# A five-layer graph network on one core: row products folded into the left projection of the graph convolutions, row sums taken as by-products

## The chip, the cores and the metric

The kernel runs on one core of one Trainium2 chip. The metric is the time of one execution on the device, in microseconds (us). The engines are named as the profile names them: PE is TensorE (matmuls), PEld its weight loads, DVE is VectorE, ACT is ScalarE, POOL is GpSimd, and SP issues the DMAs. SBUF is the working memory, PSUM the eight banks into which PE writes.

## The reference

`x` holds 64 graphs of 128 nodes with 384 features, `adj` a 128x128 adjacency for each graph. Four layers follow each other, each one `x = layernorm(x + layer(x))`. Layers 0 and 2 are attention with 12 heads. Layers 1 and 3 are graph convolutions; layer 1 consists of two of them, and only the second is added to the input of the layer and normalised. One graph convolution is, with `h` a graph's 128x384 rows:

```python
u = jnp.einsum('bid,bjd->bij', h, h) / temper          # products of rows
a = jax.nn.softmax(u, axis=-1)
delta = a * adjacency_matrix
attn = delta / (jnp.sum(delta, axis=-1, keepdims=True) + 1e-10)
hl, hs, hr = h @ wl.T + b_l, h @ ws.T + b_s, h @ wr.T + b_r
ctx = (attn * upper) @ hl + diag_a[..., None] * hs + (attn * lower) @ hr
mean, var = ctx.mean(-1, keepdims=True), ctx.var(-1, keepdims=True)
o = relu((ctx - mean) / jnp.sqrt(var + LN_EPS) * g + beta)
```

## The kernel before

The program is written engine by engine. Each engine has one queue in the order of the code, and semaphores join them. There are five phases: attention (phase 0), convolution without residual (1), convolution with residual and normalisation (2), attention (3), convolution with residual and normalisation (4). A phase runs over 32 pairs of graphs, g = 0 and g = 1 of a pair `I`; each engine has a `step` for one pair, run by `run_pairs`. A phase's results go to DRAM and come back in the next one.

To keep float32 accuracy at the speed of the chip's faster float format (fp32r), a matmul is made of three: hi times hi, hi times lo, lo times hi, where `hi` is a copy in fp32r (ACT writes it) and `lo` the rest (POOL or DVE writes it). A plain float32 matmul is issued as two instructions, each of which the profile shows.

One step of a convolution in the old order, with the lines of the profile:

- PE: products of rows of both graphs, plain float32 on `hT` (L562, 12 instructions); three projections of g = 0 (left, right, self: 27 matmuls, L580); transposes of `delta` (L587); three projections of g = 1 (27, L580); context of g = 0 in fp32r (6, L608); transposes of the next pair's rows (6, L366); context of g = 1 in plain float32 (4, L598 and L599).
- ACT: two exponentials `u_exp` (L774); `side_hi` of the left side (L795); the self bias times the diagonal, twice (L782); `side_hi` of the right side; self sides times the diagonal (L790); `dT_hi` (L799); in phase 1 the relu (L807); then `hT` and `xT_hi` of the next pair (L765, L767).
- DVE: the maximum of `u` for the softmax and its bias (L1105, L1112); `delta` and its sum (L1125); its diagonal (L1133); denominators (L1136); sides plus bias (L1158); masks (L1165); `dT_lo` (L1170); context plus self side (L1046), its statistics (L1051, L1057), centring and gain (L1062), scale and shift (L1071), relu and residual (L1081), statistics of the result (L853, L860), normalised result `y_out` (L867).
- POOL: `xT_lo` (L1380), `side_lo` (L1392), adding the self bias (L1387), and the small chains for the reciprocal square roots (L1358, L1360, L1363; L1251, L1254).

DVE, ACT and POOL close pair I-1 (statistics, normalisation, store) inside the step of pair I; `closed_by` says which. In the profile many of these tiles are called `score` and `prob`, since the convolution reuses the rooms of the attention's tiles.

## Time and profile before

| | us |
|---|---|
| median of 3 runs | 2722.49 (2721.98 to 2723.7) |
| profiled execution | 2727.75 |
| its span, first to last instruction | 2726.0 |
| phase 1, pair after pair, us a pair | 14.05 |
| phases 2 and 4, us a pair | 15.38 and 15.17 |

The span is what the profile covers; 1.75 us of the profiled execution lie outside it. Busy times are of one engine each, and an instruction of PE overlaps the next one, so that the distance from start to start is what a matmul costs, not its duration. Times in a timeline are us from the start of the span.

### The profile page before, as it was taken

How to read it: one execution, taken by the hardware profiler on the slowest of the kernel's cores; microseconds unless marked ns; L12 is line 12 of the kernel's file. 1: busy time of each engine (PE TensorE's matmuls, PEld its weight loads, DVE VectorE, ACT ScalarE, POOL GpSimd, SP SyncE). 2: the span in 40 equal slices, each digit the busy share in tenths (PEclk: the TensorE clock that was granted, in tenths of full speed). 3: DMA queues.
4: the chain of work that ended last, by engine and by line, in shares of the span. 5: the costliest groups of instructions: out<-in, count | busy, mean ns of one | idle time of the engine just before them, and what ended most of it. 6: DMA issues, size and time to landing. Idle time of an engine off the chain costs nothing.

```text
span 2726.0 us, 72772 instructions
## 1 busy us (share of the span) xinstructions
PE 2615.0 (96%) x21504; PEld 2412.2 (88%) x21504; DVE 2392.4 (88%) x5552; ACT 1503.7 (55%) x5201; POOL 1575.0 (58%) x2123
## 2 busy tenths in 40 slices
PE   7999999989999999999999899999999999999997
PEld 6999999979999999988888888989988988888887
DVE  5888888877777778999999999999999989999999
ACT  5777777765444444433334367666676653333433
POOL 2444444446555656666666556656656666666665
PEclk9999999999999999999999999999999999999999
DMA  4222222213212123222232221121122122222222
GB/s 130 66 77 77 77 69 69 74 61 113 67 62 67 62 67 116 88 79 94 77 96 77 91 92 58 58 77 58 58 67 67 58 73 77 93 80 89 84 85 65
DMA packets 177939, 210.98 MB, mean 77 GB/s; under 512 B 13776, under 2 KB 177872, under 8 KB 177872
## 3 DMA queue, kind: packets, MB, share of 16 engines
q1 hardware_dynamic: 177872, 210.16, 24.5%
q8 instruction: 33, 0.54, 0.1%
q14 instruction: 34, 0.28, 0.0%
HBM read 147.20 MB, written 62.91 MB: 77 GB/s over the span
## 4 chain that ended last, share of the span: by engine, by line
PE 49%; DVE 24%; issue 18%; POOL 6%; DVEq 1%; ACT 1%; DMA 0%; POOLq 0%; ACTq 0%; SPq 0%
PE score_psum L580 14%; PE bank L423 7%; PE bank L401 5%; PE score_psum L460 4%; PE bank L608 4%; POOL prob L1327 3%; PE score_psum L442 3%; DVE prob L1071 3%; DVE score L907 2%; PE bank L494 2%; PE bank L562 2%; PE bank L478 2%; DVE abs_max L926 2%; POOL y L1282 2%; PE bank L366 2%
## 5 line engine op out<-in xcount | busy, mean ns | idle before, releaser
L697 ACT ACTIVATE prob<-score,neg_max 128x128 f32<-128x128 f32 x1536 | 596.8, 394 | 300.2 <-DVE neg_max L916 300.2
L580 PE MATMUL score_psum<-w_hi,xT_hi 128*128 128x384 f32 x1728 | 598.9, 347 | 3.1 <-issue 3.1
L580 PE MATMUL score_psum<-w_hi,xT_lo 128*128 128x384 f32 x1728 | 581.8, 337 | 0.0
L580 PE MATMUL score_psum<-w_lo,xT_hi 128*128 128x384 f32 x1728 | 581.8, 337 | 0.0
L1392 POOL TENSOR_TENSOR side_lo<-score,side_hi 128x384 fp32r<-128x384 f32 x192 | 201.7, 1051 | 302.9 <-ACT side_hi L795 302.9
L401 PE MATMUL bank<-xT_hi,w_hi 128*128 128x256 f32 x1152 | 337.2, 293 | 12.6 <-DVE xT_lo L877 12.6
L580 PEld LDWEIGHTS score_psum<-w_hi,xT_hi 128*128 128x128 f32 x1728 | 324.9, 188 | 3.3 <-issue 3.3
L580 PEld LDWEIGHTS score_psum<-w_lo,xT_hi 128*128 128x128 f32 x1728 | 325.2, 188 | 0.0
L580 PEld LDWEIGHTS score_psum<-w_hi,xT_lo 128*128 128x128 f32 x1728 | 324.6, 188 | 0.0
L401 PE MATMUL bank<-xT_hi,w_lo 128*128 128x256 f32 x1152 | 322.8, 280 | 0.0
L401 PE MATMUL bank<-xT_lo,w_hi 128*128 128x256 f32 x1152 | 322.6, 280 | 0.0
L697 ACT ACTIVATION_READ_ACCUMULATOR prob<-score,neg_max 128x1 f32 x1536 | 295.0, 192 | 0.0
L907 DVE SCALAR_TENSOR_TENSOR score<-score_psum,s_add 128x768 f32<-128x768 f32 x256 | 243.7, 952 | 52.6 <-PE score_psum L442 48.4
L795 ACT ACTIVATE side_hi<-score 128x384 fp32r<-128x384 f32 x192 | 101.0, 526 | 291.9 <-DVE score L1158 291.9
L1387 POOL TENSOR_TENSOR score<-score,prob 128x384 f32<-128x384 f32 x192 | 219.8, 1145 | 59.9 <-ACT score L790 59.9
L916 DVE TENSOR_REDUCE neg_max<-score 128x6 f32<-128x768 f32 x256 | 242.5, 947 | 3.4
L401 PEld LDWEIGHTS bank<-xT_hi,w_hi 128*128 128x128 f32 x1152 | 217.5, 189 | 21.1 <-issue 13.9
L401 PEld LDWEIGHTS bank<-xT_lo,w_hi 128*128 128x128 f32 x1152 | 218.2, 189 | 0.0
L401 PEld LDWEIGHTS bank<-xT_hi,w_lo 128*128 128x128 f32 x1152 | 217.3, 189 | 0.0
L1380 POOL TENSOR_TENSOR xT_lo<-hT,xT_hi 128x384 fp32r<-128x384 f32 x192 | 202.6, 1075 | 25.3 <-ACT xT_hi L767 25.3
L460 PE MATMUL score_psum<-ident,prob 128*128 128x128 f32 x1536 | 198.8, 275 | 17.6 <-DVE score L907 10.1
L774 ACT ACTIVATE u_exp<-bank,u_bias 128x128 f32<-128x128 f32 x192 | 69.0, 363 | 258.6 <-DVE u_bias L1112 258.5
(114 smaller groups left out, 6778.0 us busy)
## 6 DMA issues: line engine op xcount, KB each, us to landing
between<-y_out SPq DMA_DIRECT2D x256, 192.0 KB, 1.9
x_in<-between SPq DMA_DIRECT2D x128, 384.0 KB, 3.9
x_res<-between SPq DMA_DIRECT2D x96, 384.0 KB, 3.4
adj_in<-in_adj SPq DMA_DIRECT2D x160, 128.0 KB, 3.1
x_in<-in_x SPq DMA_DIRECT2D x32, 384.0 KB, 3.3
x_res<-in_x SPq DMA_DIRECT2D x32, 384.0 KB, 3.3
out_dram<-y_out SPq DMA_DIRECT2D x64, 192.0 KB, 1.9
w_raw<-in_L_gnn_Wq SPq DMA_DIRECT2D x2, 576.0 KB, 5.8
```

Of the source, the lines that this page charges most:

```text
L401: last = nc.tensor.matmul(dst, w[a][:, weight, c, m * 128:(m + 1) * 128], xT[b][:, c, :], start=n == 0, stop=n == len(steps) - 1)
L423: last = nc.tensor.matmul(PROJ_BANKS[g][:, 0:D], xT[a][:, c, g * N:(g + 1) * N], w[b][:, 2, c, :], start=n == 0, stop=n == len(steps) - 1)
L460: last = nc.tensor.transpose(SCORE_BANKS[r][:, m * 128:(m + 1) * 128], prob[g][:, r, m, :], ident[:, :])
L580: last = nc.tensor.matmul(dst, xT[a][:, c, g * N:(g + 1) * N], w[b][:, weight, c, :], start=x == 0, stop=x == len(steps) - 1)
L608: last = nc.tensor.matmul(dst, d[a][:, x, :], h_of[b][:, x, :], start=z == 0, stop=z == len(steps) - 1)
L697: last = nc.scalar.activation(prob[g][:, r, m, :], score[g][:, r, m, :], ACT.Exp, bias=neg_max[g][:, hd:hd + 1], accum_out=p_sum[g][:, hd: ...
L795: nc.scalar.activation(side_hi[:, x, :], (h_left[0], h_right[0])[x], ACT.Copy).then_inc(sides_hi_ready, 1)
L907: nc.vector.scalar_tensor_tensor(score[g][:, rs, :, :].rearrange("p r m q -> p (r m) q"), score_psum[:, rs, 0:D], SCALE_L0 if ph["masked"] ...
L916: nc.vector.tensor_reduce(neg_max[g][:, half * H:(half + 1) * H], score[g][:, 2 * half:2 * half + 2, :, :].rearrange("p r m q -> p (r m) q ...
L1380: nc.gpsimd.tensor_tensor(xT_lo[:, :, cols], hT[:, :, cols], xT_hi[:, :, cols].bitcast(FP32), ALU.subtract).then_inc(hT_lo_ready, 1)
L1387: nc.gpsimd.tensor_tensor(h_self[g], h_self[g], diag_bias[g], ALU.add).then_inc(biased_ready, 1)
L1392: nc.gpsimd.tensor_tensor(side_lo[:, x, :], (h_left[0], h_right[0])[x], side_hi[:, x, :].bitcast(FP32), ALU.subtract).then_inc(sides_lo_re ...
```

## The change

What the changed kernel does in the convolutions (the attention phases keep their work):

- **Products of rows.** The tiles `xT_hi`, `xT_lo` and the first weight become one tile each, `hx`: the transposed rows of g = 0, the left weight, the rows of g = 1, side by side. The left projection of a graph then multiplies by 512 columns (its own rows beside the left weight) and gives `u` and the left side in one bank: 9 matmuls of 512 columns for each graph (`rows_and_left`). The 12 float32 instructions of L562 are gone, and so is `hT`.
- **Softmax.** DVE writes `u` times minus the scale to `u_neg` and takes the minimum of the row as a by-product (`copy_u`); it replaces the maximum and the bias.
- **Lo part of the rows.** DVE takes it from PSUM (`opening_lo`), POOL did before.
- **Self side.** DVE adds the bias (`copy_self`); the multiplication by the diagonal is in `sum_context`. ACT's four and POOL's two instructions for it are gone.
- **Statistics.** `sum_context` and `relu_and_residual` give the sum of each row as a by-product. POOL makes the negative mean (`c_nm`, `y_nm`), ACT the sum of squares (`square_context`, `square_result`), POOL the factor (`context_factor`, `result_factor`, for both graphs of the pair at once). DVE's statistics instructions are gone, and the normalised result is written by ACT (`normalise`).
- **The order** of every engine's step is new. The context of the second graph stays in plain float32.

```diff
@@ PE, tensor engine
-                def products_of_rows(I, g):
-                    for c in range(C):
-                        cols = hT[:, c, g * N:(g + 1) * N]
-                        last = nc.tensor.matmul(U_BANKS[g][:, 0:N], cols, cols, start=c == 0, stop=c == C - 1)
+                def rows_and_left(I, g, first):
+                    n = 2 * I + g
                     pe.wait_ge(hT_hi_ready, n + 1)
                     pe.wait_ge(hT_lo_ready, n + 1)
+                    hold(pe, dT_ready, n - 1)
+                    steps = [(a, b, c) for c in range(C) for a, b in passes]
+                    for x, (a, b, c) in enumerate(steps):
+                        last = nc.tensor.matmul(LU_BANKS[g][:, :], x_of(a, ws, c, g), hx[b][ws][:, c, g * N:g * N + D + N],
+                                                start=x == 0, stop=x == len(steps) - 1)
                 def step(i, s):
-                    products_of_rows(I, 0)
-                    products_of_rows(I, 1)
-                    project(I, 0, is_first(i))
+                    rows_and_left(I, 0, first)
+                    rows_and_left(I, 1, first)
+                    project(I, 0, 0, first)
+                    project(I, 0, 1, first)
                     transpose_delta(I, 0)
                     transpose_delta(I, 1)
-                    project(I, 1, False)
+                    project(I, 1, 0, first)
+                    project(I, 1, 1, first)
@@ ACT, scalar engine
+            def square_result(ph, i, g):
+                act.wait_ge(y_nm_ready, A + 1)
+                nc.scalar.activation(y_squares[:, :], y[g], ACT.Square, bias=y_nm[:, g:g + 1],
+                                     accum_out=y_ssq[:, g:g + 1]).then_inc(y_ssq_ready, 1)
+            def normalise(ph, i, g):
+                act.wait_ge(y_factor_step, 4 * A + 4)
+                hold(act, stored[g], 16 * (i + PAIRS * ph["p"]))
+                nc.scalar.activation(y_out[g], y[g], ACT.Identity, bias=y_shift[:, g:g + 1],
+                                     scale=y_scale[:, g:g + 1]).then_inc(result_ready, 1)
@@ DVE, vector engine
+                def opening_lo(J, g):
+                    dve.wait_ge(hT_hi_ready, n + 1)
+                    nc.vector.tensor_tensor(x_rows("lo", vs, g), RING_BANKS[g][:, 0:D].rearrange("p (c q) -> p c q", c=C),
+                                            x_rows("hi", vs, g).bitcast(FP32), ALU.subtract).then_inc(hT_lo_ready, 1)
+                def copy_u(I, g):
+                    nc.vector.tensor_scalar(u_neg[g][:, :], U_BANKS[g], -SCALE_GCN, None, ALU.mult, ALU.min,
+                                            accum_out=u_bias[g][:, 0:1]).then_inc(u_ready, 1)
-                nc.vector.scalar_tensor_tensor(y[g][:, :], c_out[g], 0.0, x_res[s][:, g, :],
-                                               ALU.max, ALU.add).then_inc(res_used, 1)
+                nc.vector.scalar_tensor_tensor(y[g], c_out[g], 0.0, x_res[s][:, g, :], ALU.max, ALU.add,
+                                               accum_out=y_total[:, g:g + 1]).then_inc(res_used, 1)
@@ POOL, gpsimd
+            def result_mean(ph, i):
+                pool.wait_ge(res_used, 2 * (i + PAIRS * ph["r"]) + 2)
+                nc.gpsimd.tensor_tensor(y_nm[:, :], y_total[:, :], less_inverse[:, :].to_broadcast([128, 2]),
+                                        ALU.mult).then_inc(y_nm_ready, 1)
```

On ACT, in one step of phase 2 (`y_nm` is the negative mean of the result, `y_shift` and `y_scale` what normalises it, `side_hi` after `left`/`right`), it stood before:

```order
L774 ACTIVATE u_exp0,u_sum0<-bank4,u_bias0 128x128
L774 ACTIVATE u_exp1,u_sum1<-bank5,u_bias1 128x128
L795 ACTIVATE side_hi<-score0 128x384
L782 ACTIVATE prob0<-vec0,d_diag0 128x384
L782 ACTIVATE prob1<-vec0,d_diag1 128x384
L795 ACTIVATE side_hi<-score0 128x384
L790 ACTIVATE score0<-score_psum,d_diag0 128x384
L799 ACTIVATE dT_hi<-dT0 128x256
L644 ACTIVATE w_hi1<-w_raw 128x1152
L790 ACTIVATE score1<-score_psum,d_diag1 128x384
L765 ACTIVATE hT<-score_psum 128x3x128
L767 ACTIVATE xT_hi<-score_psum 128x3x128
```

and it now stands:

```order
L792 ACTIVATE prob0,c_ssq<-score0,c_nm 128x384
L792 ACTIVATE prob0,c_ssq<-score1,c_nm 128x384
L832 ACTIVATE u_exp0,u_sum0<-u_neg0,u_bias0 128x128
L838 ACTIVATE side_hi<-score0 128x384
L832 ACTIVATE u_exp1,u_sum1<-u_neg1,u_bias1 128x128
L800 ACTIVATE prob1,y_ssq<-y,y_nm 128x384 x2
L843 ACTIVATE side_hi<-score0 128x384
L667 ACTIVATE w_hi1<-w_raw 128x1152
L848 ACTIVATE dT_hi<-prob0 128x256
L807 ACTIVATE y_out<-y,y_shift,y_scale 128x384 x2
L824 ACTIVATE hx_hi0<-score_psum 128x3x128 x2
```

The right side's `side_hi` (L843) now stands behind the squares of the result, and the transposed rows of the next pair (L824) behind both `y_out`. (The copy of a weight, L644 or L667, is in four of the 32 steps only.)

On POOL, in a step of a residual phase, the order was (the rows of `c_rs` for g = 0 and 1, then the sides):

```order
L1358 TENSOR_TENSOR c_rs1<-c_mv1,d_eps0 128x1
L1360 TENSOR_TENSOR c_rs1<-c_rs1,minus_half 128x1
L1363 TENSOR_TENSOR c_rs1<-c_rs1,d_sign0 128x1
L1392 TENSOR_TENSOR side_lo<-score0,side_hi 128x384 x2
L1387 TENSOR_TENSOR score0<-score0,prob0 128x384
L1251 TENSOR_TENSOR y_var<-y_mv,ln_eps 128x1
L1254 TENSOR_TENSOR y_rstd<-y_var,minus_half 128x1
L1251 TENSOR_TENSOR y_var<-y_mv,ln_eps 128x1
L1254 TENSOR_TENSOR y_rstd<-y_var,minus_half 128x1
L1387 TENSOR_TENSOR score1<-score1,prob1 128x384
L1380 TENSOR_TENSOR xT_lo<-hT,xT_hi 128x3x128 x2
```

and is now:

```order
L1386 TENSOR_TENSOR c_nm<-c_total,less_inverse 128x2
L1394 TENSOR_TENSOR c_var<-c_ssq,d_eps0 128x2
L1396 TENSOR_TENSOR c_rstd<-c_var,minus_half 128x2
L1400 TENSOR_TENSOR c_factor<-c_rstd,d_sign0 128x2
L1439 TENSOR_TENSOR side_lo<-score0,side_hi 128x384
L1408 TENSOR_TENSOR y_nm<-y_total,less_inverse 128x2
L1439 TENSOR_TENSOR side_lo<-score0,side_hi 128x384
L1415 TENSOR_TENSOR y_ssq_eps<-y_ssq,ln_eps_total 128x2
L1418 TENSOR_TENSOR y_root<-y_ssq_eps,minus_half 128x2
L1421 TENSOR_TENSOR y_scale<-y_root,root_total 128x2
L1423 TENSOR_TENSOR y_shift<-y_scale,y_nm 128x2
```

Of the six instructions of 384 elements a row two are left, and the four small ones that make the result's factor stand behind the second `side_lo`.

On DVE, at the start of a step of a residual phase of the changed kernel, behind centring (L1101):

```order
L1149 TENSOR_SCALAR u_neg0,u_bias0<-bank4 128x128
L1158 TENSOR_TENSOR score0<-bank4,vec0 128x384
L1182 SCALAR_TENSOR_TENSOR delta0,d_sum0<-u_exp0,adj_in1 128x128
L1190 SCALAR_TENSOR_TENSOR d_on_diag0,d_diag0<-delta0,ident 128x128
L1194 SCALAR_TENSOR_TENSOR d_den<-u_sum0,d_sum0 128x1
L1111 SCALAR_TENSOR_TENSOR prob0<-prob0,c_factor,vec0 128x384
L1149 TENSOR_SCALAR u_neg1,u_bias1<-bank5 128x128
L1158 TENSOR_TENSOR score1<-bank5,vec0 128x384
L1122 SCALAR_TENSOR_TENSOR y,y_total<-prob0,x_res0 128x384
L1182 SCALAR_TENSOR_TENSOR delta1,d_sum1<-u_exp1,adj_in1 128x128
L1190 SCALAR_TENSOR_TENSOR d_on_diag1,d_diag1<-delta1,ident 128x128
```

The work on the new pair (L1149, L1158, L1182, L1190) is woven with the closing of the old one (L1111, L1122); before, all of the softmax came ahead of the closing.

## Rows read from the trace of the kernel before

**Rows 1.** The page: busy time by engine, the chain that ended last.

```profile
PE 2615.0 (96%) x21504; PEld 2412.2 (88%) x21504; DVE 2392.4 (88%) x5552; ACT 1503.7 (55%) x5201; POOL 1575.0 (58%) x2123
PE 49%; DVE 24%; issue 18%; POOL 6%; DVEq 1%; ACT 1%; DMA 0%; POOLq 0%; ACTq 0%; SPq 0%
```

**Rows 2.** Stretches (length; busy PE, PEld, DVE, ACT, POOL; clock): 32, 31, 31 pairs.

```profile
607.64:1057.08 449.44, 449.31 (x2683) 429.94 (x2682) 341.80 (x1087) 216.48 (x545) 265.39 (x383) 1.00 0.22 72
1057.08:1533.83 476.75, 459.15 (x2606) 417.31 (x2605) 458.18 (x1298) 188.96 (x470) 308.09 (x495) 0.99 0.29 91
2231.10:2701.26 470.16, 455.88 (x2603) 414.64 (x2602) 453.45 (x1289) 184.85 (x465) 305.32 (x490) 1.00 0.27 85
```

**Rows 3.** Timeline of PE: phase 1, one step (start us, us, instruction).

```profile
803.97 1.50 PE L562 MATMUL bank<-hT 128*128 128x128 f32 x12
805.23 0.42 PE L580 MATMUL score_psum<-w_hi,xT_hi 128*128 128x384 f32 x1
805.49 0.34 PE L580 MATMUL score_psum<-w_lo,xT_hi 128*128 128x384 f32 x1
...
809.90 0.34 PE L580 MATMUL score_psum<-w_hi,xT_lo 128*128 128x384 f32 x1
...
817.34 0.81 PE L599 MATMUL bank<-score,dT 128*128 128x384 f32 x2
```

**Rows 4.** Timeline of PE: attention, 256 columns to a matmul.

```profile
95.80 0.28 PE L401 MATMUL bank<-xT_lo,w_hi 128*128 128x256 f32 x1
...
98.39 0.28 PE L401 MATMUL bank<-xT_hi,w_lo 128*128 128x256 f32 x1
```

**Rows 5.** Timeline of DVE, phase 2 (in brackets: idle before, ended by).

```profile
1303.81 0.14 DVE L1112 TENSOR_SCALAR u_bias<-u_nmax 128x1 f32<-128x1 f32 x1
...
1304.80 0.29 DVE L1125 SCALAR_TENSOR_TENSOR delta<-u_exp,adj_in 128x128 f32<-128x128 f32 x1 [0.46 <-ACT u_exp L774]
...
1305.51 0.29 DVE L1133 SCALAR_TENSOR_TENSOR d_on_diag<-delta,ident 128x128 f32<-128x128 f32 x1
...
1305.72 0.16 DVE L1136 SCALAR_TENSOR_TENSOR d_den<-u_sum,d_sum 128x1 f32<-128x1 f32 x1
1305.79 0.55 DVE L1158 TENSOR_TENSOR score<-score_psum,vec 128x384 f32<-128x384 f32 x1
...
1306.57 1.91 DVE L1062 SCALAR_TENSOR_TENSOR prob<-score,c_mv,vec 128x384 f32<-128x384 f32 x2
1308.40 0.61 DVE L1071 SCALAR_TENSOR_TENSOR prob<-prob,c_rs,vec 128x384 f32<-128x384 f32 x1
1308.93 0.55 DVE L1158 TENSOR_TENSOR score<-score_psum,vec 128x384 f32<-128x384 f32 x1
1309.40 0.54 DVE L1081 SCALAR_TENSOR_TENSOR y<-prob,x_res 128x384 f32<-128x384 f32 x1
```

**Rows 6.** Timeline of POOL, the same step.

```profile
1303.67 0.55 POOL L1360 TENSOR_TENSOR c_rs<-c_rs,minus_half 128x1 f32<-128x1 f32 x1
1304.30 0.19 POOL L1363 TENSOR_TENSOR c_rs<-c_rs,d_sign 128x1 f32<-128x1 f32 x1
...
1306.98 1.08 POOL L1392 TENSOR_TENSOR side_lo<-score,side_hi 128x384 fp32r<-128x384 f32 x1 [1.42 <-ACT side_hi L795]
1310.11 1.01 POOL L1392 TENSOR_TENSOR side_lo<-score,side_hi 128x384 fp32r<-128x384 f32 x1 [2.05 <-ACT side_hi L795]
```

**Rows 7.** Timeline of ACT, the same step.

```profile
1304.12 0.37 ACT L774 ACTIVATE u_exp<-bank,u_bias 128x128 f32<-128x128 f32 x1 [3.27 <-DVE u_bias L1112]
...
1306.38 0.53 ACT L795 ACTIVATE side_hi<-score 128x384 fp32r<-128x384 f32 x1 [1.46 <-DVE score L1158]
1306.81 1.11 ACT L782 ACTIVATE prob<-vec,d_diag 128x384 f32<-128x384 f32 x2
```

**Rows 8.** Groups by line and shape: form xcount | busy us, mean ns | idle before.

```profile
L1264 POOL TENSOR_TENSOR y_rstd<-y_var,minus_half 128x2 f32<-128x2 f32 x64 | 47.2, 738 | 11.2 <-POOL y_var L1260 6.4
L877 DVE TENSOR_TENSOR xT_lo<-bank,xT_hi 128x384 fp32r<-128x384 f32 x128 | 65.4, 550 | 6.3 <-ACT xT_hi L653 6.1
```

More of the change, by code:

```diff
@@ L400, in wide @@
                     for n, (a, b, c) in enumerate(steps):
-                        last = nc.tensor.matmul(dst, w[a][:, weight, c, m * 128:(m + 1) * 128], xT[b][:, c, :],
+                        last = nc.tensor.matmul(dst, w_of(a, ws, weight)[:, c, m * 128:(m + 1) * 128], x_both(b, ws, c),
                                                 start=n == 0, stop=n == len(steps) - 1)
@@ new lines, in project @@
+                def project(I, g, which, first):
+                    n = 2 * I + g
+                    weight, free, in_psum = ((1, right_ready, right_in_psum), (2, self_ready, self_in_psum))[which]
+                    if g == 1:
+                        hold(pe, free, n - 1)
+                    if first and g == 0:
+                        await_weight(weight)
+                    dst = RING_BANKS[2 * g + which][:, 0:D]
+                    steps = [(a, b, c) for c in range(C) for a, b in passes]
+                    for x, (a, b, c) in enumerate(steps):
+                        last = nc.tensor.matmul(dst, x_of(a, ws, c, g), w_of(b, ws, weight)[:, c, :],
+                                                start=x == 0, stop=x == len(steps) - 1)
+                    last.then_inc(in_psum, 1)
@@ L754, in attention, with square_context @@
                 copy_att(PAIRS * (k + 1) - 1, 1)
+            def square_context(ph, i, g):
+                n = 2 * (i + PAIRS * ph["k"]) + g
+                act.wait_ge(c_nm_ready, i + PAIRS * ph["k"] + 1)
+                hold(act, c_ssq_ready, n)
+                hold(act, c_factor_step, 3 * (i + PAIRS * ph["k"] - 1) + 1)
+                nc.scalar.activation(squares[:, :], c_sum[g], ACT.Square, bias=c_nm[:, g:g + 1],
+                                     accum_out=c_ssq[:, g:g + 1]).then_inc(c_ssq_ready, 1)
@@ L756, in convolution, with relu, opening_xT @@
+            def relu(ph, i, g):
+                act.wait_ge(c_out_ready, 2 * (i + PAIRS * ph["k"]) + g + 1)
+                hold(act, result_ready, 2 * (i + PAIRS * ph["p"]) + g)
+                hold(act, stored[g], 16 * (i + PAIRS * ph["p"]))
+                nc.scalar.activation(y_out[g], c_out[g], ACT.Relu).then_inc(result_ready, 1)
             def convolution(ph):
-                k, p = ph["k"], ph["p"]
-                def opening_hT(J, g):
+                k, p, ws = ph["k"], ph["p"], ph["p"] % 2
+                def opening_xT(J, g):
@@ L793, in side_high, with left_high @@
-                def side_high(I, x):
-                    act.wait_ge(sides_ready, 4 * I + x + 1)
-                    nc.scalar.activation(side_hi[:, x, :], (h_left[0], h_right[0])[x], ACT.Copy).then_inc(sides_hi_ready, 1)
+                    nc.scalar.activation(u_exp[g][:, :], u_neg[g][:, :], ACT.Exp, bias=u_bias[g][:, 0:1],
+                                         scale=-1.0, accum_out=u_sum[g][:, 0:1]).then_inc(u_exp_ready, 1)
+                def left_high(I):
+                    act.wait_ge(left_ready, 2 * I + 1)
+                    hold(act, ctx_in_psum, 2 * I - 1)
+                    nc.scalar.activation(side_hi[:, 0, :], h_left[0], ACT.Copy).then_inc(left_hi_ready, 1)
@@ L1053, in context_mean @@
[L1053 to L1063 removed]
+                dve.wait_ge(self_ready, n + 1)
@@ L1415, in convolution @@
+                    if cph and cph["r"] is not None:
+                        result_factor(cph, ci)
                 before = PHASES[ph["p"] - 1]
```

515 lines of the change are left out of this document (247 added, 268 removed).

## The prediction, on record before the changed kernel ran

> **What bounds the kernel now.** I read the page first, then stretches, then timelines of single steps. The page says that PE is busy 96% and that the chain that ended last lies on PE for 49% and on DVE for 24% [rows 1]. That is a mean over stages with different limits, so the stretches decide. In phase 1 PE is busy 449.3 of 449.4 us and DVE only 341.8: PE bounds it, at 449.44/32 = 14.05 us a pair (14.01 where the loop has settled). In phases 2 and 4 DVE is busy 458.2 of 476.8 us and 453.5 of 470.2, and PE no longer fills the time; they need 15.38 and 15.17 us a pair, 15.27 in the mean [rows 2]. There DVE is the bound, with one idle of 0.46 us in a step, for the exponential [rows 5]. Nothing else of the program is changed in its work, so phases 0 and 3 are taken to stay.
>
> **PE's share of the change.** The twelve float32 instructions go: L562 starts at 803.97 and the next line at 805.23, so 1.26 us a pair [rows 3]. Eighteen matmuls grow from 384 to 512 columns. (The context, with the float32 one of g = 1 that ends at 817.34 [rows 3], stays.) From 805.49 to 809.90 there are 25 steps of 384 columns, 0.176 us each (0.173 in other stretches) [rows 3]; from 95.80 to 98.39 there are 22 of 256 columns, 0.118 each [rows 4]. So 128 columns cost 0.056 us, 512 columns take 0.230, and the eighteen cost 18 x 0.056 = 1.0 us more. Net 0.26 us less: PE alone would need 13.75 us a pair. The Trainium skill (TensorE: Matmul & The Clock Gate, Back-to-back issue gap) gives 518 cycles of a 2.4 GHz clock for 512 columns, an estimate of 0.216 us; by it PE would need 13.5. No row here has 512 columns with a weight load each.
>
> **DVE's share.** Gone are four statistics of the context, four of the result, both normalised results (L867), the maximum and its bias; new are two more sides with bias and two lo parts, 0.47 us each by the distance from L1158 to L1081 (1308.93 to 1309.40) [rows 5]. Summed by such distances, DVE's step is about 10.6 us, and up to 12 with the waits for POOL below. DVE is no longer the bound anywhere. The question is what is late next.
>
> **What is late next: one chain from pair to pair.** In a residual phase every step of the changed kernel holds this chain, from the first left projection of pair I to that of pair I+1. Times are us after the start of the former.
>
> 1. First projection, 9 matmuls: the second starts after about 0.3, seven more at 0.230, the last one's result 0.39 later. DVE starts at 2.35.
> 2. `copy_u` has 128 columns from PSUM and a by-product like `delta`, which takes 0.29 [rows 5]: 2.63.
> 3. Exponential and back: L1112 ends at 1303.95 and `delta` starts at 1304.80, so 0.85 [rows 5, 7]: 3.48.
> 4. `delta` and its diagonal, 0.21 each (1305.51 to 1305.72) [rows 5]: 3.91.
> 5. `side_lo` of the left side. ACT has its hi part at about 3.7 (exponential from 2.80, 0.35, then 0.53 as L795 [rows 7]), so POOL arrives at 3.77, while DVE works from SBUF to SBUF. What happens then is in the trace: two L1062 of 0.53 each take 1.83 us (1306.57 to 1308.40) where POOL's L1392 arrives at 1306.98 [rows 5, 6]. POOL gets in between the two and DVE stands for about 0.97. So 4.88.
> 6. Denominator 0.07, scale and shift 0.53 (1308.40 to 1308.93): 5.48.
> 7. `copy_u` 0.20 and left side 0.47 of g = 1, relu and residual of g = 0 0.46 (1309.40 and its next, as L1158): 6.61. The maximum's 0.28 us instruction stood 0.20 before its next.
> 8. `delta`, diagonal, denominator of g = 1: 0.50, 7.11.
> 9. Scale and shift, then relu of g = 1, which reads it: 0.61 + 0.54 [rows 5]: 8.26.
> 10. POOL's mean: 0.08 + 0.19 (L1363) [rows 6]: 8.53.
> 11. ACT's two squares of 384 columns: two L782 take 1.11 with 0.60 for one, so 0.51 apart; reading the by-product adds 0.09. So 0.1 + 2 x 0.60 [rows 7]: 9.83.
> 12. `side_hi` of the right side, queued behind them: 0.53 [rows 7], 10.36.
> 13. `side_lo` of the right side on POOL: 0.07 + 0.97 to the next [rows 6], 11.40.
> 14. The result's factor, queued behind that: 0.27, then the power for two graphs 0.71 to 0.74 [rows 8] and 0.08, then 0.27 and 0.19 (1303.67 to 1304.30 is 0.63 for 0.55, so 0.08 from one to the next [rows 6]): 12.92.
> 15. ACT's two `y_out`, with a scale and a bias to read: 0.1 + 2 x 0.60, 14.22.
> 16. `hx_hi` of the next pair, queued behind them: 0.49, 14.71. PE has had the transposed rows ready since about 13.4.
> 17. `hx_lo` on DVE: 0.06 + 0.55 [rows 8]: 15.32. PE: 15.38.
>
> Waits are more numerous than before. A start behind three waits came 0.17 after its signal (1303.95 to 1304.12), one behind a single wait 0.04 [rows 5, 7]: 0.065 for each. Seven or eight more stand in the chain (mean, squares, factor, `y_out`, `delta`, PE), of which the 0.1 in 11 and 15 hold some: 0.3. So **15.7 us a pair**, against 15.27. Unknown: squares and `y_out` (between 0.51 and 0.67 each, so -0.3 to +0.3 together), the waits (0 to 0.5): 15.1 to 16.1. PE's own 13.75 us does not bind, but PE also waits for `dT_lo`, which stands on DVE until POOL's second `side_lo` ends at 11.4 (PE is ready at 10.7), and then a further 0.5 us or so for `hx_lo`.
>
> The cover that is lost is L562: before, PE began a pair with `hT` alone, and 1.26 us of products hid POOL's `xT_lo`; now the first matmul wants hi and lo.
>
> The stand of point 5 weighs most, and its 0.97 is taken in full: two L1062 with a POOL instruction between them start 1.83 us from the next line, where L1071, alone, has 0.53 [rows 5, 6]; the lower bound is nothing, where POOL finds DVE idle or working from PSUM. The Trainium skill (SBUF — State Buffer, SBUF: two separate sides) says that VectorE with two SBUF inputs and GpSimd share a pair of ports, held for a whole instruction. By that rule, the trace agrees, and no time of the two would be shared.
>
> **Phase 1** has no residual: points 9 (second half) to 11 and 13 to 15 shrink. `dT_lo` is ready at about 10.4 (PE wants it at 10.7), `hx_lo` at 13.4 (13.7). So PE's 13.75: 32 x -0.26 = -8.3 us.
>
> **The ends.** After the last context the old order needed about 8 us; the new one passes from DVE to POOL to ACT and back twice: some 3 us more, once at the end (also hidden in part at the start of phase 3).
>
> **Sum.** Phases 2 and 4: 64 x (15.7 - 15.27) = +27.5. Phase 1: -8.3. Ends: +3. Together +22. The profiled execution's 2727.75 becomes 2750; it lies 5.3 us above the median of the runs, and against the median, 2722.5, I predict **2745 us**. A difference of 0.2% (5.4 us) is about what a measurement of this kernel can tell from no change.
>
> **Rivals.**
> - *POOL does not get in at point 5*, or finds DVE idle. The margin is small: POOL arrives 0.2 us before the scale and shift starts. The pair needs 14.8: 64 x -0.47 - 8.3 + 3 = -35, **2687 us**. For it: the arrival hangs on three sums. Against: both L1062 and L1071 show POOL getting in. 17%.
> - *PE bounds all three phases* at 13.75, as it would if steps 12 to 15 overlap the next pair. 64 x -1.52 - 8.3 + 3 = -103, **2620 us**; by the row of DVE's busy time alone one would expect this. Against: ACT's order puts `hx_hi` behind `y_out`, and `y_out` behind POOL's second `side_lo`. 9%.
> - *The chain is right and 0.35 to 0.6 us shorter* than summed, because waits are passed while the engine works: 15.2 to 15.3 a pair, **2717 us**, faster or no change. 20%.
> - *Worse*: a second stand of DVE, `delta` of g = 1 late for PE's transposes (ready 7.1, wanted 7.4), or slower loads for `x_both`, whose 256 columns now lie in two pieces (3456 matmuls; 5 ns each would be 17 us; nothing in the trace speaks for it): 16.2 a pair, **2777 us**. 10%.
> - The forecast: 44%.
>
> **How the numbers follow.** Slower needs more than 15.44 a pair (64 x 0.17 - 5.3 = 5.4). The forecast is on that side nearly whole, with the case "worse": 0.52. Within 0.2%: 15.28 to 15.44, 0.10. Faster: both first rivals and more than half of the third: 0.38. Range: the forecast alone spans 2707 to 2770; taking in the first rival, and leaving out PE as the bound and the upper half of "worse", it is 2680 to 2770. The forecast alone: 2720 to 2770.
>
> **What would show it.** In phases 2 and 4 a step of 15.7 us with idle time on all engines: PE some 0.7 us before the first matmul of the context of g = 0, for `dT_lo`, and 0.5 us before the left projection, for `hx_lo`; DVE busy about 12 of 15.7; ACT with idle time before `y_out`, ended by POOL's `y_shift`. L1111 of g = 0 near 1.4 us instead of 0.6 would show point 5. Phase 1 at 13.75 with PE full. The prediction is wrong if `y_out` ends before PE's transposes of the next rows, or if PE's idle time in phase 2 is under 0.3 us.

## The result, and the profile after

| | before | changed |
|---|---|---|
| median, us | 2722.3 | 2817.99 |
| ratio to before | | 1.035, 95% interval 1.033 to 1.037 |
| profiled execution, us | 2727.75 | 2817.96 |
| its span, us | 2726.0 | 2816.2 |
| a pair in phase 1, in its middle, us | 14.01 | 13.64 |
| a pair in phases 2 and 4, in their middle, us | 15.26 | 16.9 (16.7 where the clock is full) |

The changed kernel is slower by 3.5%. The forecast was 2745 us with a range of 2680 to 2770: the direction was right, the size far too small, and the time lies 48 us above the range. (One execution, of 7705.58 us, was slow; it counts in the median and not in the ratio, and the other three took 2817.51 to 2818.01 us.)

The page of the changed kernel, busy time by engine, beside [rows 1]:

```profile
PE 2595.3 (92%) x20352; PEld 2324.6 (83%) x20352; DVE 2287.7 (81%) x5488; ACT 1536.8 (55%) x5393; POOL 1100.6 (39%) x1614
```

PE, DVE and POOL are all busy for less time than before (ACT for 33 us more, at 55%), and the kernel takes 90 us of span more. So no engine's load is the cause; the engines must wait for each other. Stretches of the changed kernel, with the columns of [rows 2]: phase 1, then 31 pairs of phase 2, then 31 pairs of phase 4:

```profile
605.50:1045.55 440.05, 438.11 (x2305) 391.90 (x2305) 365.62 (x1150) 179.34 (x477) 110.09 (x191) 1.00 0.23 73
1045.55:1567.26 521.71, 452.61 (x2234) 391.30 (x2233) 398.47 (x1240) 219.82 (x588) 152.81 (x336) 0.96 0.26 83
2269.58:2788.22 518.64, 450.21 (x2232) 388.19 (x2233) 393.45 (x1231) 213.91 (x579) 154.25 (x335) 0.97 0.24 77
```

By these stretches phase 1 takes 9.4 us less; their bounds before are not the first instruction of a pair, and from pair to pair it is 13.64 us instead of 14.01, 0.37 a pair or 12 us (forecast: 0.26 and 8.3). In phase 2 no engine is near full: PE 452.6 of 521.7 us, DVE 398.5. The last column but two, the granted clock, has fallen from 0.99 and 1.00 to 0.96 and 0.97: that is new too. By PE's first instruction of a pair, the two kernels compare so: phase 2 starts 10.7 us earlier (1045.55 for 1056.21); phases 2 and 3 together take 51.3 us more, of which 5.8 lie behind the start of phase 2's last pair, in its end and in phase 3, where the forecast had nothing; phase 4 with the end takes 49.5 more, of which 1.6 lie behind the start of the last pair (26.4 before, 28.0 now; the forecast had 3 for the ends).

Now one step of phase 2 of the changed kernel. The first left projection of the pair starts at 1433.42, the next pair's at 1450.05: 16.63 us. Timeline of DVE, beside [rows 5]:

```profile
1435.90 0.29 DVE L1149 TENSOR_SCALAR_CACHE_REDUCE u_neg<-bank 128x128 f32<-128x128 f32 x1 [0.26 <-PE bank L585]
...
1437.11 0.29 DVE L1182 SCALAR_TENSOR_TENSOR delta<-u_exp,adj_in 128x128 f32<-128x128 f32 x1 [0.45 <-ACT u_exp L832]
...
1437.45 1.15 DVE L1190 SCALAR_TENSOR_TENSOR d_on_diag<-delta,ident 128x128 f32<-128x128 f32 x1
...
1440.60 0.29 DVE L1190 SCALAR_TENSOR_TENSOR d_on_diag<-delta,ident 128x128 f32<-128x128 f32 x1
...
1440.89 0.61 DVE L1111 SCALAR_TENSOR_TENSOR prob<-prob,c_factor,vec 128x384 f32<-128x384 f32 x1
1441.54 0.56 DVE L1122 SCALAR_TENSOR_TENSOR y<-prob,x_res 128x384 f32<-128x384 f32 x1
1442.02 0.08 DVE L1122 DVE_READ_ACCUMULATOR y<-prob,x_res 128x1 f32 x1
...
1449.25 1.02 DVE L1141 TENSOR_TENSOR hx_lo<-score_psum,hx_hi 128x384 fp32r<-128x384 f32 x2 [1.22 <-ACT hx_hi L824]
```

The same diagonal (L1190) takes 1.15 us for g = 0 and 0.29 for g = 1: the first one stands, that is, it holds DVE 0.86 us longer than its work needs. Timeline of POOL in this step, beside [rows 6]:

```profile
1437.42 1.02 POOL L1439 TENSOR_TENSOR side_lo<-score,side_hi 128x384 fp32r<-128x384 f32 x1
1442.35 0.20 POOL L1408 TENSOR_TENSOR y_nm<-y_total,less_inverse 128x2 f32<-128x2 f32 x1 [3.90 <-DVE y L1122]
1444.67 1.01 POOL L1439 TENSOR_TENSOR side_lo<-score,side_hi 128x384 fp32r<-128x384 f32 x1 [2.13 <-ACT side_hi L843]
1445.64 0.38 POOL L1415 TENSOR_TENSOR y_ssq_eps<-y_ssq,ln_eps_total 128x2 f32<-128x2 f32 x1
1446.10 0.69 POOL L1418 TENSOR_TENSOR y_root<-y_ssq_eps,minus_half 128x2 f32<-128x2 f32 x1
1446.95 0.20 POOL L1421 TENSOR_TENSOR y_scale<-y_root,root_total 128x2 f32<-128x2 f32 x1 [0.17 <-POOL y_root L1418]
1447.22 0.20 POOL L1423 TENSOR_TENSOR y_shift<-y_scale,y_nm 128x2 f32<-128x2 f32 x1
```

`side_lo` starts 0.03 us before DVE's long diagonal. Timeline of ACT, beside [rows 7]:

```profile
1442.73 0.62 ACT L800 ACTIVATE prob<-y,y_nm 128x384 f32<-128x384 f32 x1 [2.79 <-POOL y_nm L1408]
1443.26 0.19 ACT L800 ACTIVATION_READ_ACCUMULATOR prob<-y,y_nm 128x1 f32 x1
1443.47 0.62 ACT L800 ACTIVATE prob<-y,y_nm 128x384 f32<-128x384 f32 x1
...
1444.09 0.51 ACT L843 ACTIVATE side_hi<-score 128x384 fp32r<-128x384 f32 x1
...
1447.54 1.30 ACT L807 ACTIVATE y_out<-y,y_shift,y_scale 128x384 f32<-128x384 f32 x2 [2.64 <-POOL y_shift L1423]
1448.75 0.84 ACT L824 ACTIVATE hx_hi<-score_psum 128x384 fp32r<-128x384 f32 x2
```

Mean, squares, right side, its `side_lo`, factor, `y_out`, `hx_hi`, `hx_lo`: the chain of the forecast, link by link. And PE, at the end of this step:

```profile
1446.07 0.41 PE L628 MATMUL bank<-side_hi,dT_hi 128*128 128x384 f32 x1 [1.76 <-issue]
...
1447.21 0.82 PE L385 MATMUL score_psum<-ident,x_in 128*128 128x128 f32 x6
1447.86 0.81 PE L618 MATMUL bank<-score,prob 128*128 128x384 f32 x2
1448.51 0.81 PE L619 MATMUL bank<-score,prob 128*128 128x384 f32 x2
1450.05 0.49 PE L585 MATMUL bank<-hx_hi 128*128 128x512 f32 x1 [0.73 <-DVE hx_lo L1141]
```

PE idles twice: 1.76 us by the records before the context of g = 0 (for `dT_lo`, which DVE started at 1444.93 and ended at 1445.96) and 0.73 before the next left projection. About a third of the steps end differently, here one that began at 1280.62:

```profile
1293.36 0.41 PE L628 MATMUL bank<-side_hi,dT_hi 128*128 128x384 f32 x1 [1.86 <-issue]
...
1294.52 1.48 PE L385 MATMUL score_psum<-ident,x_in 128*128 128x128 f32 x6
1295.80 1.48 PE L618 MATMUL bank<-score,prob 128*128 128x384 f32 x2
1297.08 1.19 PE L619 MATMUL bank<-score,prob 128*128 128x384 f32 x2
1297.79 0.71 PE L585 MATMUL bank<-hx_hi 128*128 128x512 f32 x1
```

Two L618 take 1.28 us to the next line, 0.65 above: the matmuls behind the idle time run at the lower of the clock's two levels (1.2 instead of 2.4 GHz) until after the next pair has begun, and then PE is what comes last: this step took 17.17 us, at a granted clock of 0.90 in the mean. The forecast had nothing of this.

### The profile page after: what moved, and what is told of

Same layout as the page of the kernel before. It is cut to its first block and busy times, and to the rows that moved or that the text cites. A ratio compares the mean times of both kernels' runs of the same rounds, so it can differ in the third digit from the quotient of the medians.

```text
span 2816.2 us, 69776 instructions
## 1 busy us (share of the span) xinstructions
PE 2595.3 (92%) x20352; PEld 2324.6 (83%) x20352; DVE 2287.7 (81%) x5488; ACT 1536.8 (55%) x5393; POOL 1100.6 (39%) x1614
## 5 line engine op out<-in xcount | busy, mean ns | idle before, releaser
L599 PE MATMUL score_psum<-w_hi,hx_hi 128*128 128x384 f32 x1152 | 395.2, 343 | 0.0
L599 PE MATMUL score_psum<-w_hi,hx_lo 128*128 128x384 f32 x1152 | 387.4, 336 | 0.0
L599 PE MATMUL score_psum<-w_lo,hx_hi 128*128 128x384 f32 x1152 | 386.6, 336 | 0.0
L585 PE MATMUL bank<-hx_hi 128*128 128x512 f32 x576 | 241.8, 420 | 39.4 <-DVE hx_lo L1141 28.6
L585 PE MATMUL bank<-hx_hi,hx_lo 128*128 128x512 f32 x576 | 226.5, 393 | 0.0
L585 PE MATMUL bank<-hx_lo,hx_hi 128*128 128x512 f32 x576 | 225.6, 392 | 0.0
L599 PEld LDWEIGHTS score_psum<-w_lo,hx_hi 128*128 128x128 f32 x1152 | 216.7, 188 | 3.7
L599 PEld LDWEIGHTS score_psum<-w_hi,hx_hi 128*128 128x128 f32 x1152 | 216.4, 188 | 3.7
L599 PEld LDWEIGHTS score_psum<-w_hi,hx_lo 128*128 128x128 f32 x1152 | 216.2, 188 | 0.0
L478 PE MATMUL score_psum<-ident,prob 128*128 128x128 f32 x1536 | 199.0, 276 | 16.2 <-DVE score L948 10.1
L1357 POOL TENSOR_TENSOR prob<-prob,p_scale 128x768 f32<-128x768 f32 x128 | 188.2, 1470 | 10.1
```

Source lines behind the costliest of these rows:

```text
L478: last = nc.tensor.transpose(SCORE_BANKS[r][:, m * 128:(m + 1) * 128], prob[g][:, r, m, :], ident[:, :])
L585: last = nc.tensor.matmul(LU_BANKS[g][:, :], x_of(a, ws, c, g), hx[b][ws][:, c, g * N:g * N + D + N], start=x == 0, stop=x == len(steps) - 1)
L599: last = nc.tensor.matmul(dst, x_of(a, ws, c, g), w_of(b, ws, weight)[:, c, :], start=x == 0, stop=x == len(steps) - 1)
L1357: nc.gpsimd.tensor_tensor(heads[:, part, :], heads[:, part, :], p_scale[g][:, part].unsqueeze(2).to_broadcast([128, H, N]), ALU.mult).then ...
```

## The experiments

Three theories stood against each other. **Chain**: the time of a step is that of one chain through DVE, POOL and ACT, set by the order on ACT's and POOL's queues. **Rate**: the new instructions and their waits cost what they cost, in whatever order. **Clock**: PE's idle time makes PE itself slow. Ratios are to the kernel before, with their 95% intervals.

**The order on ACT.** First the transposed rows ahead of the normalisation:

```diff
+                    if not is_last(i):
+                        opening_xT(J, 0)
+                        opening_xT(J, 1)
                     if cph:
                         for g in range(2):
                             (normalise if resid else relu)(cph, ci, g)
-                    if not is_last(i):
-                        opening_xT(J, 0)
-                        opening_xT(J, 1)
```

> The changed kernel with one edit on ScalarE: the transposed rows of the next pair (opening_xT, L824) are copied ahead of the normalisation of the old pair (L807), in all three convolution phases. It tells whether the queue behind y_out holds the next pair. Chain theory (from pair to pair the time goes DVE, POOL's mean, ACT's squares, POOL's factor, ACT's y_out, ACT's hx_hi, DVE's hx_lo, PE): hx_hi could start at about 14.4 us of a step instead of 15.4, when the transposes are done, so PE starts the next pair when its own float32 context ends, 15.9 after the last start where the clock is full: 64 x (15.9 - 17.0) = -70, 2748 us. Clock theory (PE's clock falls to half after its idle time of 2 us before the context, which stays here): in such steps the context ends at 17.6, so of the 70 us a third to a half comes back: 2760 to 2785. Rival, by rate (the new instructions and their waits cost what they cost, in whatever order): 2818, within 5. Phase 1 should stay at 13.63 a pair by all of them.

Measured: 2767.9 us, ratio 1.0167 (1.0146 to 1.0187), 50 us less, inside what the clock theory expected (2760 to 2785). Most steps take 15.6 to 15.8 us; four in the middle of phase 2 and five in phase 4 take 16.9 to 17.25, and in them the clock had fallen (granted clock 0.90 to 0.92). ACT, in the step that began at 1414.55, starts `hx_hi` when the transposes are done, and `y_out` behind it:

```profile
1428.82 0.87 ACT L824 ACTIVATE hx_hi<-score_psum 128x384 fp32r<-128x384 f32 x2 [2.82 <-PE score_psum L385]
1429.58 1.30 ACT L807 ACTIVATE y_out<-y,y_shift,y_scale 128x384 f32<-128x384 f32 x2
```

**Then the right side and `dT_hi` ahead of the squares:**

```diff
+                    right_high(I)
+                    split_weights(p + 1, split_here(i))
+                    delta_high(I)
                     if resid:
                         square_result(cph, ci, 0)
                         square_result(cph, ci, 1)
-                    right_high(I)
-                    split_weights(p + 1, split_here(i))
-                    delta_high(I)
```

> The changed kernel with one edit on ScalarE: right_high (L843) and delta_high (L848) stand ahead of the two squares of the result (L800) instead of behind them. Chain theory: the squares then start at about 10.4 instead of 9.45, but side_lo of the right side starts on GpSimd at 9.9 instead of 11.4 and no longer stands ahead of the factor when the squares are done (11.9), so y_out starts at about 13.75 instead of 14.25 and the step shrinks by 0.45 us: 64 x -0.45 = -29, 2789 us. PE's context of g = 0 should start at about 11.3 instead of 12.8, and PE's idle time should move to a place ahead of the left projection (about 2 us there). Rival (POOL's queue is not what y_out waits for): the later squares make it slower by 0.9 a step, 2875. Rate theory: 2818.

Measured: 2764.3 us, ratio 1.0153 (1.0133 to 1.0173), 54 us less where 29 were expected. The step is 15.85 and 15.97 in turn. The chain shrank by 0.77 instead of 0.45 (the factor, too, is shorter when it doesn't follow a long POOL instruction, 1.71 us to `y_out` instead of 1.90), and but for one near the start of phase 2 no step is at the lower clock any more: PE's idle times of 1.8 and 0.7 us have become 0.31 and 1.42:

```profile
1426.99 0.41 PE L628 MATMUL bank<-side_hi,dT_hi 128*128 128x384 f32 x1 [0.31 <-issue]
...
1431.64 0.49 PE L585 MATMUL bank<-hx_hi 128*128 128x512 f32 x1 [1.42 <-DVE hx_lo L1141]
```

**Both:**

> Both edits of the two runs before at once (ScalarE's order: right_high, delta_high, the two squares of the result, opening_xT twice, normalise twice). Chain theory: the parts are not additive. PE's context of g = 0 starts near 11.3, the transposes of the next rows come at 12.5, ScalarE is free for hx_hi at 13.1, hx_lo is there when PE's float32 context ends at 14.2, and the normalisation no longer stands in any loop that closes in less: 14.2 a pair, 64 x (14.2 - 17.0) = -179, 2639 us, faster than the kernel before the change by 3%. With the clock full, since PE hardly idles. If the two gains only add (1.1 + 0.45 a pair): 2719. Rate theory: 2818.

Measured: 2663.85 us, ratio 0.9783 (0.9765 to 0.9802). The step is 14.22, as the chain theory said, and the parts do far more together than one by one. The total lies 25 us above the expectation, since a middle step saves 2.68 us and not 2.8, and the first and last steps of a phase, shorter to begin with, save less. The same instructions, in another order on one engine, turn +3.5% into -2.2%: the rate theory falls here.

**The factor ahead of `side_lo` on POOL:**

```diff
-                    side_low(I, 1)
                     if cph and cph["r"] is not None:
                         result_factor(cph, ci)
+                    side_low(I, 1)
```

> The changed kernel with one edit on GpSimd: the four small instructions of the result's factor (L1415 to L1423) stand ahead of side_lo of the right side (L1439) instead of behind it. It tells apart whether POOL's queue alone is the cause. Chain theory: the factor would be ready at about 12.7 instead of 14.15 and y_out would end at 14.0, but side_lo of the right side then ends at 13.75, so PE's context of g = 0 starts at 13.8 instead of 12.75, the transposes of the rows are ready at 15.5, hx_lo at 16.2, and the float32 context ends at 16.9: a step of 16.9 as before, 2800 to 2830. Rival (the one position of the factor is the fault): 1.0 us less a step, 2754.

Measured: 2825.72 us, ratio 1.0375 (1.0355 to 1.0396): the time that the chain theory gave, but not by its working. It expected 16.9 us for every step. Where the clock is full a step takes 16.2, so that the edit did shorten it by 0.5 (the first half of the context needs only the left side); but 35 of 62 steps are at the lower clock and take 17.3 to 17.9, and that takes the gain back. The rival's 1.0 us a step did not come at either clock. PE in one of those, begun at 1435.96:

```profile
1447.97 0.41 PE L628 MATMUL bank<-side_hi,dT_hi 128*128 128x384 f32 x1 [1.11 <-ACT dT_hi L848]
...
1449.47 0.41 PE L628 MATMUL bank<-side_hi,dT_hi 128*128 128x384 f32 x1 [0.74 <-POOL side_lo L1439]
...
1451.37 1.49 PE L618 MATMUL bank<-score,prob 128*128 128x384 f32 x2
```

**`side_lo` of the left side behind the mean, on POOL:**

```diff
-                    side_low(I, 0)
                     if cph and cph["r"] is not None:
                         result_mean(cph, ci)
+                    side_low(I, 0)
```

> The changed kernel with one edit on GpSimd: side_lo of the left side (L1439, first one) stands behind the mean of the result (L1408) instead of ahead of it. It takes away what VectorE stands for near 4.4 us of a step (denominator L1194 or scale L1111, 0.8 us longer than alone). Port theory (the two engines exclude each other there, and that stand lies on the chain): everything from the scale of g = 0 on comes 0.75 to 0.8 earlier, the mean at 8.15 instead of 8.95, y_out at about 13.4, and the step is 15.75 where the clock is full, against 16.6 to 16.8: 64 x -(17.0 - 15.75 to 15.95) = -67 to -80, 2738 to 2751 us, and d_eps (L1203) should now show a stand near 8.4, off the chain. Rival (the long denominator only shows an overlap of the records, or VectorE would have waited for the exponential of g = 1 anyway): 2818, within 10.

Measured: 2759.41 us, ratio 1.0137 (1.0118 to 1.0156), 59 us less where 67 to 80 were expected; steps of 15.79 and 16.02. DVE in the step begun at 1410.69: the first diagonal is short, and the stand is now at `d_eps`, two elements a row, off the chain:

```profile
1414.72 0.29 DVE L1190 SCALAR_TENSOR_TENSOR d_on_diag<-delta,ident 128x128 f32<-128x128 f32 x1
...
1418.97 0.99 DVE L1203 SCALAR_TENSOR_TENSOR d_eps<-d_den 128x2 f32<-128x2 f32 x1
```

Behind the first step of each phase this run has no steps at the lower clock either. Without those 9 us (below) the stand is worth 50 us, 0.78 a pair.

**Matmuls that fill PE's idle time**, their result overwritten by the context:

```diff
+                    for x in range(8 if ph["r"] is not None else 0):
+                        nc.tensor.matmul(CTX_BANKS[g][:, 0:D], x_of("hi", ws, 0, 1), w_of("hi", ws, 1)[:, 0, :], start=True, stop=True)
                     pe.wait_ge(dT_hi_ready, I + 1)
                     pe.wait_ge(dT_lo_ready, I + 1)
```

> The changed kernel with eight matmuls of 384 columns added on TensorE ahead of the context of g = 0, in the residual phases only; they use tiles that lie ready, and their result is overwritten by the context, so the outputs are those of the kernel. 8 x 0.175 = 1.4 us fit into PE's idle 2.0 us there. Clock theory (PE falls to half its clock behind its idle time, so the transposes take 0.21 instead of 0.11 and the float32 context 0.64 instead of 0.32 an instruction, and these steps last 17.2 instead of 16.6 to 16.8): no such steps any more, every step 16.6 to 16.75, 64 x -0.25 = -16, 2802 us. Rival (the clock follows something else, or those steps would be as long anyway): 2818, or a little more.

Measured: 2815.47 us, ratio 1.0343 (1.0324 to 1.0362), not told apart from the changed kernel by its interval. In the middle of the phases all steps are 16.63 to 16.8, none at the lower clock; but the first steps of the two phases grew by 1.4 each, 2.8 us together. So once more, with the first step left out (`8 if ph["r"] is not None and not first else 0`):

> As the run with eight added matmuls ahead of the context of g = 0, but not in the first step of a phase, where the context is not late and they made each first step 1.4 us longer. It settles the price of TensorE's half-clock steps. In the trace of the first such run no step was at half clock and the mean step was 16.72 instead of 16.9, 64 x -0.18 = -11.5 us, and the two first steps gave 2.8 back; yet its timed executions were only 1 to 7 us below the changed kernel. Clock theory: 2818 - 11 = 2807 (2804 to 2812) in the timed executions too. Rival (the steps at half clock are rarer without a profile, or the added matmuls cost in another place): 2812 to 2818.

Measured: 2808.85 us, ratio 1.0314 (1.03 to 1.0328), against 1.035 (1.033 to 1.037): 9 us. (That is 6.6 us below the first such run, of which 2.8 are the first steps; the rest is of the size of that run's own spread, 2811.31 to 2817.03.) The stretch from 1100 to 1400, of the changed kernel:

```profile
1100.00:1400.00 300.00, 260.70 (x1270) 224.94 (x1268) 226.24 (x705) 124.06 (x335) 87.05 (x193) 0.95 0.24 76
```

and of the run with the added matmuls:

```profile
1100.00:1400.00 300.00, 278.16 (x1435) 242.69 (x1434) 229.73 (x717) 126.28 (x342) 89.60 (x198) 1.00 0.25 79
```

PE does more work, DVE gets through 1.7% more of its own (717 instructions for 705), and the clock is 1.00. A middle step takes 16.72 us instead of 16.9. The clock theory is right, and a small part.

**A scratch tile for each square**, which takes away ACT's wait on itself:

```diff
-        squares, y_squares = room[0][6], room[1][6]
+        squares = [room[g][6] for g in range(2)]
...
-                hold(act, c_ssq_ready, n)
...
-                nc.scalar.activation(squares[:, :], c_sum[g], ACT.Square, bias=c_nm[:, g:g + 1],
+                nc.scalar.activation(squares[g], c_sum[g], ACT.Square, bias=c_nm[:, g:g + 1],
...
-                hold(act, y_ssq_ready, 2 * A + g)
...
-                nc.scalar.activation(y_squares[:, :], y[g], ACT.Square, bias=y_nm[:, g:g + 1],
+                nc.scalar.activation(squares[g], y[g], ACT.Square, bias=y_nm[:, g:g + 1],
```

> The changed kernel with one edit: the squares of g = 0 and of g = 1 (L792, L800) go to a scratch tile each instead of to one for both, and so the second square needs no wait on the first. The outputs are the same. The trace of the changed kernel shows the second square 0.72 to 0.74 after the first, where the two y_out, which don't wait on each other, are 0.61 apart; the forecast took 0.60 for both. Chain theory (the wait of an engine on its own instruction before is a term of the sum, 0.12 us for each pair of squares): the squares are 0.61 apart, the step is 0.12 shorter by the result's squares and, where the exponential waits for the context's, up to 0.24: 64 x -0.12 to -0.24 = -8 to -15, 2803 to 2810 us. Rival (the distance is the accumulator's read-out, and ScalarE's waits on itself cost nothing): 2818, within 3.

Measured: 2791.22 us, ratio 1.0246 (1.0231 to 1.0262), 27 us less, more than expected. The squares of the result are 0.62 apart, where they were 0.74:

```profile
1435.02 0.62 ACT L798 ACTIVATE prob<-y,y_nm 128x384 f32<-128x384 f32 x1 [2.71 <-POOL y_nm L1406]
...
1435.64 0.60 ACT L798 ACTIVATE prob<-y,y_nm 128x384 f32<-128x384 f32 x1
```

A step takes 16.45 instead of 16.69 (the mean of the 16.62 and 16.76 that the changed kernel's steps take in turn at full clock): 64 x 0.24 = 15 us. Behind the first step of each phase the steps at the lower clock are gone as well, which is 9 more. Together 24 of 27. The spacing of the squares is only a part of the 0.24: in the step begun at 1425.85 the factor starts 11.92 us after the first left projection instead of 12.22; 0.07 of this lie ahead of the mean, 0.07 between the mean and the first square (0.31 from start to start instead of 0.38, with one wait fewer), and 0.12 between the squares. The edit gives the second square a tile of its own and takes away its wait; the two were not tried apart.

**More edits on top of the two on ACT.** With POOL's as well:

> The two edits of ScalarE's order (right_high and delta_high ahead of the squares, opening_xT ahead of normalise) together with the one on GpSimd (side_lo of the left side behind the mean). With the first two a step is 14.2, and PE idles 0.45 us ahead of the context, for dT_lo, which waits for side_lo of the right side on GpSimd. Chain theory: side_lo of the right side moves from 9.8 to about 9.35, but VectorE stands in d_eps until then and writes the masks 0.3 later, so dT_lo ends at 10.9 instead of 11.1: 13.9 to 14.1 a pair, 64 x -0.2 = -13, 2650 us (2640 to 2660). If gains add up as in the run with the one edit (0.8 or more a pair): 2613. The floor by PE alone is 13.63 a pair, as in phase 1: 2627.

Measured: 2653.76 us, ratio 0.9747 (0.973 to 0.9764), 14.0 a pair. And DVE's masks and self side ahead of `delta_eps` and `delta_sign`:

> The same three edits and a fourth, on VectorE: the two masks (L1219) and the self side of g = 0 (L1173) stand ahead of d_negative, d_eps and d_sign (L1200 to L1209). The masks then come at about 8.4 instead of 9.5, delta_high at 9.0, and dT_lo ends when side_lo of the right side on GpSimd does, near 10.5: before PE wants it (10.74). Chain theory: no idle time of PE in a step, 13.64 a pair as in phase 1, 64 x (13.64 - 14.2) = -36 against the kernel with two edits, 2628 us, 3.5% faster than the kernel before the change. If something else holds a step (VectorE has 11.7 us of work, ScalarE and GpSimd less): up to 2664.

Measured: 2650.72 us, ratio 0.9736 (0.9719 to 0.9753): a miss. The step stayed at 14.0. DVE, step begun at 1372.04, while POOL has two `side_lo` from 1380.27 to 1382.28:

```profile
1380.93 0.55 DVE L1173 TENSOR_TENSOR score<-score_psum,vec 128x384 f32<-128x384 f32 x1
1381.40 0.91 DVE L1200 TENSOR_SCALAR d_negative<-d_den 128x2 f32<-128x2 f32 x1
1382.22 0.15 DVE L1203 SCALAR_TENSOR_TENSOR d_eps<-d_den 128x2 f32<-128x2 f32 x1
1382.34 0.17 DVE L1209 TENSOR_SCALAR d_sign<-d_negative 128x2 f32<-128x2 f32 x1
1382.42 0.42 DVE L1224 TENSOR_TENSOR dT_lo<-prob,dT_hi 128x256 fp32r<-128x256 f32 x1
```

The stand had moved to the first SBUF-only instruction, a small one, and the three small ones then stood ahead of `dT_lo`. So `delta_low(I)` ahead of them:

> The kernel with four edits (2651 us) and a fifth on VectorE: dT_lo (L1224) stands ahead of d_negative, d_eps and d_sign (L1200 to L1209). With four edits VectorE stands in d_negative, 0.91 instead of 0.16 us, until side_lo of the right side ends on GpSimd at 10.25, and then has three small instructions before dT_lo, which ends at 10.80, a little after PE wants it. Port theory: dT_lo itself stands until 10.2 and ends at 10.5 to 10.75, PE idles no more: 13.65 to 13.75 a pair instead of 14.0, 64 x -0.3 = -19, 2632 us. Rival (something else holds the step): 2651.

Measured: 2636.3 us, ratio 0.9671 (0.9655 to 0.9687); steps of 13.65 and 13.85. And with the scratch tiles:

> All five edits of order and the scratch tiles for the squares. Chain theory: the loop through the squares no longer binds where PE does, so that the scratch tiles give nothing in the middle of a phase: as the kernel with five edits, 2632 us (2625 to 2640), the price of one and the same wait being 0.1 us a step where it lies on the chain and nothing where it doesn't. If waits cost wherever they stand, another 8 to 15 us less.

Measured: 2631.4 us, ratio 0.9659 (0.9645 to 0.9674), steps of 13.64 and 13.73. Its stretch from 1100 to 1400 shows PE without idle time:

```profile
1100.00:1400.00 300.00, 300.00 (x1579) 266.80 (x1578) 264.26 (x880) 148.52 (x416) 103.84 (x242) 1.00 0.30 96
```

This is the fastest version: 3.4% faster than the kernel before, 6.6% than the changed one (2631.4 against 2817.99). The edit of the squares was worth 15 us where they lay on the chain, and here 5, within the spread of the runs (2629.07 to 2633.43 against 2633.21 to 2639.89).

## Why the prediction was wrong

**What held.** PE's share of the change: forecast 13.75 us a pair, measured 13.64 in phase 1. The bound: a chain through four engines, in the order of the forecast; all its signs came in kind but one (point 5), though the step and PE's idle time before the context are larger than it said. Every edit that the chain theory called a gain was one, if rarely of the size it gave (29 us became 54, 8 to 15 became 27, 67 to 80 became 59), and putting the links in order took PE back to its bound.

**The step that failed** is the paragraph behind point 17: "Seven or eight more stand in the chain ... 0.3". Forecast and measured start of each link, us after the first left projection (step at 1433.42, at full clock):

| link | forecast | measured | late |
|---|---|---|---|
| `copy_u` g = 0 | 2.35 | 2.48 | 0.13 |
| `delta` g = 0 | 3.48 | 3.69 | 0.21 |
| `copy_u` g = 1, after the stand | 5.48 | 5.71 | 0.23 |
| scale g = 1 | 7.11 | 7.47 | 0.36 |
| POOL's mean | 8.34 | 8.93 | 0.59 |
| squares | 8.63 | 9.31 | 0.68 |
| right `side_hi` | 9.83 | 10.67 | 0.84 |
| factor | 11.40 | 12.22 | 0.82 |
| `y_out` | 13.02 | 14.12 | 1.10 |
| `hx_lo` | 14.77 | 15.83 | 1.06 |
| PE | 15.38 | 16.63 | 1.25 |

The durations of the large instructions were right; what is late is what stands between them: 1.25 us, of which 0.3 had been allowed. It is spread thin. DVE's diagonal waits for `delta`, which DVE itself has just made (0.34 and 0.32 from start to start, 0.21 in the forecast, from rows where another instruction stood between the two); the mean starts 0.25 after the by-product of the relu has been read; the second square on ACT comes 0.12 later than without its wait and with a tile of its own; POOL's four dependent instructions take 1.90 from start to `y_out` instead of 1.62; PE starts 0.2 later than a bare hand-over. The forecast bounded the waits at 0 to 0.5 for all, from one wait with three signals, and did not price apart what a reader of a by-product waits for behind its read-out, nor a wait on the own engine. For POOL it took 0.08 for the latter, from `c_rs`; the same step of the kernel before has another such pair with 0.18:

```profile
1314.17 0.55 POOL L1254 TENSOR_TENSOR y_rstd<-y_var,minus_half 128x1 f32<-128x1 f32 x1 [0.18 <-POOL y_var L1251]
```

Of these gaps only ACT's wait between the squares was taken away in an experiment; the others are read from the trace. 0.95 x 64 = 61 us.

**The clock** was not in the forecast at all: 9 us by the added matmuls. The forecast's steps were all of one length; 18 of the 57 middle steps here are at the lower clock. The forecast saw that PE would idle before the context (it had 0.7 us there; 1.76 came), but took idle time to cost only itself. 2745 + 61 + 9 = 2815, against 2818 (steps at full clock take 16.62 and 16.76 in turn; by their mean the 61 are 63).

**Point 5** was right as to place and price (0.97 forecast, 0.86 in the row, 0.78 a pair by the experiment), wrong as to the instruction: the diagonal or the denominator stands, not the scale and shift. The Trainium skill (SBUF — State Buffer, SBUF: two separate sides) says that the lock is also taken by VectorE in its 2-port modes; by that rule, `d_negative` with its one SBUF input may stand, and in the run with four edits it did, 0.91 us against 0.16 in the changed kernel.

**The rivals.** "POOL does not get in" would have given 2759, not 2687, since the missing terms stay (the run with `side_lo` behind the mean). "PE bounds all three phases" (2620) is where the reordered kernel arrives (2631): the sum of work was right, and the condition named against it, ACT's order with `hx_hi` behind `y_out` and `y_out` behind the second `side_lo`, is what two of the edits took away. "Worse" (16.2 a pair) had the right side and named other causes; none of them was seen (PE starts the transposes of `delta` 0.18 behind the matmul before, and no engine waits for a load of `x_both` in the middle of phase 2). Where single measured gaps on DVE and PE in the starts of steps come from (0.13 and 0.2) was not tried.

## What to carry to other kernels

When an edit moves work from one busy engine to three idle ones, count hand-overs: list the chain from one iteration to the next and give each link its own wait, each by-product its read-out; here they came to 1.25 us of 16.6 where 0.3 had been allowed, and decided the size. Then look at each queue for an instruction of this chain that stands behind one that nobody waits for: two such places on ACT, one on POOL and two on DVE turned +3.5% into -3.3% with the same work (-3.4% with the scratch tiles). After each such edit ask what becomes late next, since parts are far from additive (-50 and -54 us alone, -154 together).
